# A graph network on one core: stores of the base and node stages issued from ScalarE's queue

### Which function is being tuned?

```python
for l in range(L):
    feats = [_gat(h, gat_W[l, r], gat_asrc[l, r], gat_adst[l, r], gat_bias[l, r], rels[r][0], rels[r][1], rels[r][2]) for r in range(R)]
    comb = jnp.concatenate([h] + feats, axis=1)
    z = jnp.tanh(comb @ mlp_W1[l] + mlp_b1[l]) @ mlp_W2[l] + mlp_b2[l]
    z = z + h
    mu = jnp.mean(z, axis=-1, keepdims=True)
    var = jnp.var(z, axis=-1, keepdims=True)
    h = (z - mu) / jnp.sqrt(var + EPS) * ln_g[l] + ln_b[l]
```

### Which lines change?

The stores of u, r and xc in the base stages are issued by ScalarE, after the second turn of the following chunk, and the stores of the node stages by ScalarE at the end of its loop's turn two chunks later (in layer 0 the loop is one turn longer for this). SyncE keeps the loads and its waits at the ends of the stages. VectorE now waits for the last stores of layer 1 before it writes the points of the hyperbolic part.

```diff
--- before.py
+++ after.py
@@ -462,20 +462,13 @@
             for c in range(2):
                 load_x(c)
             sp.wait_ge(s_scattered[0], 16 * TE * (l + 1))
-            for c in range(NCHUNK + 1):
+            for c in range(NCHUNK):
                 if c < NCHUNK:
                     if c >= 2:
                         sp.wait_ge(ph["ur"], ph.upto("ur", c - 1))
                     sp.dma_start(flat(b_corr[c % 2]), chunk(corr_dram[0], c, D, CN)).then_inc(ph["corr"][c % 2], 16)
                     if c >= 2:
                         load_x(c)
-                if c:
-                    sp.wait_ge(ph["ur"], ph.upto("ur", c))
-                    k = (c - 1) % 3
-                    for t, table in enumerate((u_dram, r_dram)):
-                        sp.dma_start(chunk(table, c - 1, D, CN), flat(b_ur[k][:, t])).then_inc(s_base_store[k], 16)
-                    if l == 0:
-                        sp.dma_start(chunk(xc_dram, c - 1, D, CN), flat(b_x[(c - 1) % 2])).then_inc(s_base_store[k], 16)
             for c in range(NCHUNK - 3, NCHUNK):
                 sp.wait_ge(*base_store(l, c))
 
@@ -522,8 +515,6 @@
                     load_u(c + 1)
                     load_f(c + 1)
                 if c >= 2:
-                    sp.wait_ge(ph["h"], ph.upto("h", c - 1))
-                    sp.dma_start(chunk(x0_dram if l else gat_table, c - 2, D, CN), flat(n_x[(c - 2) % 3])).then_inc(s_node_store[(c - 2) % 3], 16)
                     if c < NCHUNK:
                         load_r(c)
             for c in range(NCHUNK - 3, NCHUNK):
@@ -807,11 +798,22 @@
                 act.wait_ge(ph["mm"], ph.upto("mm", q + 1))
                 act_copy(b_ur[c % 3][:, :, 8 * j:8 * j + n, :],
                          ps[0:P, at:at + n * 2 * D].rearrange("p (t k w) -> p k t w", k=2, w=D)).then_inc(ph["out"], 1)
+            def store(c):
+                act.wait_ge(ph["ur"], ph.upto("ur", c + 1))
+                k = c % 3
+                for t, table in enumerate((u_dram, r_dram)):
+                    act.dma_start(chunk(table, c, D, CN), flat(b_ur[k][:, t])).then_inc(s_base_store[k], 16)
+                if l == 0:
+                    act.dma_start(chunk(xc_dram, c, D, CN), flat(b_x[c % 2])).then_inc(s_base_store[k], 16)
+
             for q in range(3 * NCHUNK):
                 act_turn(act, ph, q, PAIRS[q % 3])
                 if q:
                     rows(q - 1)
+                if q >= 3 and q % 3 == 1:
+                    store(q // 3 - 1)
             rows(3 * NCHUNK - 1)
+            store(NCHUNK - 1)
 
         def act_node(act, l):
             ph = NODE[l]
@@ -865,7 +867,7 @@
                     A.activation(n_q[n % 2], y, ACT.Square).then_inc(ph["sq"], 1)
                     act.sem_inc(ph["y"], 1)
 
-            for c in range(NCHUNK + (LIN if l else 1)):
+            for c in range(NCHUNK + (LIN if l else 2)):
                 turn_lin(c - LIN, 0)
                 tanh(c)
                 turn_lin(c - LIN, 1)
@@ -877,6 +879,9 @@
                 square_r(c - 2)
                 turn_z(c, 2)
                 square_y(c - LIN)
+                if 0 <= c - 2 < NCHUNK:
+                    act.wait_ge(ph["h"], ph.upto("h", c - 1))
+                    act.dma_start(chunk(x0_dram if l else gat_table, c - 2, D, CN), flat(n_x[(c - 2) % 3])).then_inc(s_node_store[(c - 2) % 3], 16)
 
         def act_square(act, ph, asked, told, value, out_, in_):
 
@@ -1966,6 +1971,8 @@
                 done(ph["point"])
                 if s:
                     reset()
+            for c in range(NCHUNK - 3, NCHUNK):
+                dve.wait_ge(*node_store(1, c))
             steps(dve, NCHUNK, point)
             reset()
```

### Where does the old version spend its time?

How to read it: one execution, slowest core, us unless ns; L and a number is a source line. 1 busy time by engine, 2 the same in 40 slices (tenths; PEclk the granted TensorE clock), 3 DMA queues, 4 the chain that set the end, 5 groups by cost and what they waited for, 6 DMA issues and landing times.

```text
span 5211.6 us, 34801 instructions
## 1 busy us (share of the span) xinstructions
PE 1623.8 (31%) x8230; PEld 1362.0 (26%) x8230; DVE 2747.6 (53%) x5257; ACT 995.9 (19%) x1421; POOL 3068.9 (59%) x2679
## 2 busy tenths in 40 slices
PE   0116341333444522522504255688000055200000
PEld 0016341222333411421503234577000033200000
DVE  7771266571114677003656700377788255777355
ACT  0003110111222210211201022355114022233000
POOL 2777677777741257776787777322047777067422
PEclk9999996776676555555958677776555566555555
DMA  3131211003555421122110045554145611000233
GB/s 131 25 128 40 73 31 27 19 15 126 179 186 203 185 83 29 32 57 59 30 27 16 15 153 196 213 205 174 42 144 171 214 23 24 0 13 16 75 120 115
DMA packets 176244, 471.12 MB, mean 90 GB/s; under 512 B 57175, under 2 KB 73696, under 8 KB 176113
## 3 DMA queue, kind: packets, MB, share of 16 engines
q1 hardware_dynamic: 92912, 388.55, 21.0%
q0 software_dynamic: 83200, 81.09, 7.9%
HBM read 257.09 MB, written 220.92 MB: 92 GB/s over the span
## 4 chain that ended last, share of the span: by engine, by line
POOL 39%; DVE 21%; issue 14%; PE 10%; DMA 9%; ACT 4%; SPq 2%; DVEq 1%; ACTq 0%; POOLq 0%
POOL arena L654 24%; POOL corr_dram L683 9%; PE ps L1017 7%; DVE arena L1312 6%; POOL agg_dram L699 5%; DVE pool_b L1312 3%; DVE pool_a L1312 3%; DVE scratch L1321 2%; PE ps L1140 2%; DMA agg_dram<-arena 2%; DVE small L1321 2%; POOL small L709 1%; DMA pool_b<-in_x 1%; DMA pool_a<-in_x 1%; DMA pool_a<-gat_table 1%
## 5 line engine op out<-in xcount | busy, mean ns | idle before, releaser
L683 POOL DMA_INDIRECT corr_dram<-arena,out_i x800 | 874.2, 1093 | 262.7 <-issue 262.7
L1312 DVE TENSOR_TENSOR arena<-arena 128x40 f32<-128x40 f32 (+5 forms) x551 | 328.4, 615 | 1263.9 <-ACT arena L727 1167.9
L709 POOL TENSOR_TENSOR small<-small,power 128x20 f32<-128x20 f32 x60 | 211.5, 3526 | 819.6 <-DVEq L1306 819.6
L727 ACT ACTIVATE tr<-ps 128x256 f32<-128x256 f32 (+1 forms) x760 | 383.0, 510 | 1525.0 <-PE ps L1054 854.9
L654 POOL DMA_INDIRECT arena<-pair_dram,pair_i x400 | 458.7, 1147 | 162.4 <-issue 127.4
L654 POOL DMA_INDIRECT arena<-point_dram,src_i x200 | 236.4, 1182 | 263.9 <-DMA point_dram<-pool_b 203.3
L699 POOL DMA_INDIRECT agg_dram<-arena,out_i x200 | 242.8, 1214 | 222.9 <-DVEq L1306 159.6
L1312 DVE TENSOR_TENSOR pool_b<-pool_b 128x128 f32<-128x128 f32 (+1 forms) x1275 | 317.1, 290 | 22.2
L654 POOL DMA_INDIRECT arena<-in_x,dst_i x200 | 203.8, 1019 | 151.0 <-DVEq L1306 90.4
L1017 PE MATMUL ps<-base_w,tr 128*128 128x256 f32 x800 | 233.2, 438 | 103.3 <-ACT tr L727 103.3
L654 POOL DMA_INDIRECT arena<-point_dram,dst_i x200 | 224.3, 1121 | 60.9 <-issue 60.9
(11 more groups left out here) (291 smaller groups left out, 4858.7 us busy)
## 6 DMA issues: line engine op xcount, KB each, us to landing
arena<-corr_dram SPq DMA_DIRECT2D x80, 640.0 KB, 6.6
corr_dram<-pool_a SPq DMA_DIRECT2D x40, 640.0 KB, 8.3
u_dram<-arena SPq DMA_DIRECT2D x40, 640.0 KB, 3.0
r_dram<-arena SPq DMA_DIRECT2D x40, 640.0 KB, 4.8
pair_dram<-arena SPq DMA_DIRECT2D x20, 820.0 KB, 3.5
corr_dram<-arena,out_i POOLq DMA_INDIRECT x800, 2.1
xc_dram<-arena SPq DMA_DIRECT2D x20, 640.0 KB, 6.5
pool_a<-u_dram SPq DMA_DIRECT2D x20, 640.0 KB, 5.2
```

Source lines behind the costliest of these rows:

```text
L683: gp.indirect_dma_start(corr_dram[d], bass.IndirectOffsetOnAxis(ap=out_i[d][0:P, t:t + 1], axis=0), G[d][:, t, 0:D], None, bounds_check=li ...
L709: GP.tensor_tensor(small[0:P, 4 + s, :], small[0:P, 2 + s, :], power[0:P, 1:2].broadcast_to([P, CN]), ALU.pow).then_inc(ph["rstd"], 1)
L727: return A.activation(dst, src, ACT.Copy)
L1312: link(V.tensor_tensor(o, x, y, op), w)
```

### What were the times without the change?

| what | value |
|---|---|
| time before, median of 3 runs (lowest to highest) | 5217.06 us (5216.11 to 5222.61) |
| the profiled execution's own time, its span | 5213.33 us, 5211.6 us |
| busy in the span: TensorE, VectorE, ScalarE, GpSimd | 1623.8, 2747.6, 995.9, 3068.9 us |
| base stage of layer 0, from 1240 to 1600: DMA share, rate; ScalarE, VectorE busy | 0.56, 190 GB/s; 75.42, 55.04 us |
| node stage of layer 0, from 1620 to 1900: the same | 0.46, 170 GB/s; 75.23, 188.08 us |
| base stage of layer 1, from 3040 to 3300: the same | 0.56, 194 GB/s; 69.70, 25.36 us |
| node stage of layer 1, from 3340 to 3640: the same | 0.55, 194 GB/s; 162.83, 228.67 us |
| issue of the last scatter of direction 1 in layer 0 | 1503.60 us |
| hardware queue that SyncE issues on: packets, MB, share of 16 engines' span | 92912, 388.55, 21.0% |
| GpSimd's queue: the same | 83200, 81.09, 7.9% |

### What happened to the run time?

The kernel now needs 1.5% less time.

The changed kernel takes 5138.32 us (median of 4, 5132.92 to 5145.06) against 5216.59 us; the ratio is 0.9853 with a 95% interval of 0.9841 to 0.9864. It is 78 us faster. The profiled execution took 5145.06 us, the slowest of the four, so its span (5143.3 us) shows 68 us of it.

The account below looks back on a forecast made before the run. The prediction took the base stages as bound by a serial chunk loop waiting for x behind stores, layer 1 capped by scatters, node stages by VectorE and partners; 62 + 18 = 80 us saved gave 5137 us, between 5100 and 5178.

Parts of the forecast that it names:

- The two queues share the DMA engines about evenly.: Base stages: loads and stores on two queues stretch each other; x lands at about 9.3 us, saving 3.1 us a turn.
- The forecast that ScalarE would issue the stores 1 us later than before: Base stages: ScalarE issues the stores about 1 us later than before, in time in which it waits for x.
- three stores at 6.6 us in front of the loads: Layer 0 base stage before the change: stores land 2.2 us apart, so three put about 6.6 us before the loads.
- the loads alone at 5.5 us: Base stage: loads alone would land some 5.5 us after VectorE's end.
- Layer 0, forecast 62 us: Base stage of layer 0: 3.1 us saved a turn, 62 us in twenty turns.
- The saving of a turn: Base stage of layer 0: 3.1 us saved in a turn of 19.35 us.
- Layer 1, forecast 18 us: Base stage of layer 1: two stores, so less saved; at most 22 us, 18 us with scatters slowed by denser traffic.
- the cap: Layer 1: GpSimd's last scatter must land before the node stage adds its rows, so at most 22 us are to be had.
- The node stages, forecast without effect: Node stages: bound by VectorE and its partners, so moving their stores off SyncE has little effect.
- The way to the slower side: Stores take most DMA engines, scatters slow, x lands no earlier; ScalarE's issue adds some 15 us in node stages: 5232 us; slower 0.03.

### Why was the prediction right?

The forecast was 5137 us, 80 us faster; measured were 5138.32 us, 78 us faster. The direction, the place and the sum held; one of its terms was too large, one too small, and its picture of the second queue was wrong in part. That the sum came within 2 us is partly luck: the two terms, read from the profiled execution, are 49 and 23 us, 72 us in all.

**The main cause.** In a base stage a chunk is a serial loop: VectorE's signal, the load of x, TensorE and ScalarE, VectorE again. Before, the stores of u, r and xc were issued ahead of the loads, and TensorE had x 12.4 us after the signal. (Times after the signal are counted from the first issue behind it.) In the changed kernel the loads go out together with the first store, and TensorE has x after 9.7 us. What counts is where the loads stand in the order of issue, not on whose queue the stores are:

| layer 0: order of issue after VectorE's signal | queues | first issue to TensorE's start on x | mean turn | kernel |
|---|---|---|---|---|
| stores, then loads (before) | one | 12.4 us | 19.1 us | 5217 us |
| stores, then loads | two | 12.0 us | 19.1 us | 5237 us |
| loads and stores side by side (the change) | two | 9.7 us | 16.2 us | 5138 us |
| loads, then stores | one | 7.3 us | 13.8 us | 5100 us |

With the loads made to wait until ScalarE had issued the stores on its own queue, the gain was gone (5236.67 us). With everything on SyncE's one queue and only the order turned round, the kernel took 5100.02 us, 38 us less than with two queues. The 5237 us in the table do not come from the turns of layer 0, which were as before, but mainly from layer 1 (below).

**"The two queues share the DMA engines about evenly."** This step was wrong as a general statement, though its size was right (x forecast after 9.3 us, measured after 9.7). Where both queues were issued to at once, loads and stores stretched each other: u landed 6.7 us after its issue instead of 3.0, r 8.7 instead of 4.8. Where the loads were issued 1.9 us behind the first store, no sharing was seen: the stores landed 3.0, 4.4 and 6.5 us after their issues, as on one queue. Counted from its own issue x took 9.3 us in the changed kernel and 9.7 before (1389.88 to 1399.20, 1415.73 to 1425.43), so the gain of 2.7 us in this turn is an issue that comes 2.3 us earlier after the signal and 0.4 us of landing. The forecast that ScalarE would issue the stores 1 us later than before did not hold in this turn: it stood ready and issued the first at the moment of the first load.

The forecast put three stores at 6.6 us in front of the loads and the loads alone at 5.5 us. With the stores issued behind the loads on one queue x came after 7.3 us, so taking the stores out of the way gave 5.1 us there. How 9.3 us follows from even sharing was not worked out in the forecast; that it came near 9.7 is luck in part.

**Layer 0, forecast 62 us, measured 49.** The saving of a turn was right (3.1 us forecast; 19.13 - 16.19 = 2.9 us measured), the number of turns was not. x of the first two chunks is loaded ahead, and the last turn ends without a load; 17 intervals between x loads take part (1242.96 to 1568.25 before, 1243.55 to 1518.76 after), and 17 x 2.9 is 50.

**Layer 1, forecast 18 us, measured 23.** Here the node stage must wait for GpSimd's last scatter. I had taken 4 us off the cap for scatters slowed by denser traffic. They were not: the last one was issued at 3297.83 before and at 3250.60 after, 47.2 us earlier, as much as the whole layer began earlier. VectorE started 23.2 us earlier than that shift alone gives, and SyncE waited 15.5 us for the scatters. So the cap was the real term: a turn fell from 15.1 to 13.2 us (17 turns, 3035.83 to 3292.14 before, 2986.97 to 3210.85 after), which without the scatters would have been some 32 us by estimate. With the loads issued ahead of the stores on one queue the wait rose to 35 us, and layer 1 gave 26.7 us, only 3.5 more.

**The node stages, forecast without effect.** Right: with only their stores moved to ScalarE the kernel took 5215.08 us (ratio 0.9999, 0.9989 to 1.0008), with only the base stages' stores moved 5138.22 us.

**The way to the slower side** that was named, stores on a queue of their own taking the DMA engines from the loads, did not come, since the loads were not issued later than the stores. With that order forced the kernel was slower, 5237 us; that this is close to the 5232 us named is chance, for it came by another way. The stores landed no sooner than on one queue, and of the 17 us lost up to the node stage of layer 1 in the profiled execution, 14 fell in layer 1, where the loads had to wait for ScalarE to issue the stores.

On issuing from several engines the Trainium skill says (DMA: Bandwidth & Descriptors, section "Issuing engines are not separate DMA queues") that all run on the same 16 DMA engines, interleave, and save only the sequencer's time to initiate. The runs agree: the loads' earlier issue is 2.3 of the 2.7 us that the second queue gave in the turn compared, and one queue with the loads first was faster still (5100 us). The same page's section "Queues, rings and completion order" has each DMA engine go round-robin, by packets, between the queues that have work for it. Read plainly, loads issued 1.9 us behind the first store would then have taken a share while the stores were still moving, and the stores would have landed later than on one queue; they landed after the same 3.0, 4.4 and 6.5 us, so here the measurement differs from the rule read in this way.

What stays open is why the order of issue held across two queues; no run took that apart. What the loads would take with no store near them was not measured either.

One more order was not tried. In the kernel the load of x itself waits only until TensorE has transposed the chunk that lay in its buffer; it comes after VectorE's signal because SyncE issues it behind the corr load, which does wait for that signal. Before the change TensorE was done with the buffer at

```profile
1391.88 0.38 PE L1140 MATMUL ps<-ident,pool_b 128*128 128x128 f32 x2
```

and the load into it was issued at 1415.73, 23.5 us later. Issued ahead of the corr load, x might not stand in the loop at all; what that would give, no run shows.

### What carries over to other kernels?

Before moving stores to another engine's queue, look at which transfer the next work waits for and issue that one first: in this kernel the order alone, on one queue, gave 117 us, and the second queue 78. Then look whether it is issued behind a wait that it does not need itself. Count the turns that really wait, without the prefetched and the last ones, and look for the next limit (here the scatters), which caps what a faster loop can bring. A wait that makes loads follow another engine's issue can cost more than the shared queue did: with it the kernel took 5237 us against 5217.

### What did the hardware show that was not expected?

- Transfers on two hardware queues landed as if served in the order of issue: with the loads 1.9 us behind the first store on a queue of their own, the three stores of 640 KB landed 3.0, 4.4 and 6.5 us after their issues, as with all on one queue, and x 9.73 us after its issue against 9.70.
- The issue itself takes longer behind a backlog: in the turns shown, the load of corr took SyncE 0.86 us behind three stores on its own queue and 0.33 to 0.35 us in front of them or with them on the other queue; the two pieces of x took 2.71 us behind the stores on one queue, 2.61 us behind those on the other queue, and 0.87 to 0.94 us in front or beside.
- GpSimd's scatters, on a third queue, hardly changed their pace: the last of direction 1 in layer 0 was issued at 1503.60 before, at 1502.93 after, and at 1507.69 with the loads issued first on one queue, where the DMA rate was highest (255 GB/s between 1300 and 1480, against 192 before and 220 after).
